# A layer of polynomial attention and a low-rank FFN on eight cores: the running sums of K'V move from GpSimd into the matmuls and VectorE

## What was changed

The K'V sums of a pair now come in four units, one for each group of four own tiles, instead of three units of 6, 5 and 5. A key tile is multiplied once, with its V repeated as the moving operand, into its own slot and all later slots of the group, so that a slot holds the prefix sum within the group; the sum of V is made in the same way with up to four columns of ones. VectorE empties the first unit by two copies and each later unit by two additions that add the last slot of the group before. GpSimd adds nothing any more; it waits for the last unit and makes `msnap` and `pref`. The declared weight of a sum unit is 14 instead of 11.

```diff
--- before.py
+++ after.py
@@ -57,9 +57,7 @@
     out = []
     for g in range(4):
         out += [("kv", 4 * g + i, 16) for i in range(4)]
-        out += [("q", g, 16), ("kt", g, 8)]
-        if g:
-            out.append(("m", g - 1, 11))
+        out += [("q", g, 16), ("kt", g, 8), ("m", g, 14)]
     return out
 
 
@@ -71,7 +69,6 @@
 FILL_STEPS = 63
 ON_ACT = ("kv", "q")
 NU_ACT = sum(k in ON_ACT for k, _, _ in UNITS)
-M_OWN = ((0, 6), (6, 11), (11, 16))
 
 
 def fill_goal(n):
@@ -113,7 +110,7 @@
     b2d = nc.dram_tensor("b2l", [128, D], F32, kind="ExternalInput").ap()
     tril_d = nc.dram_tensor("tril", [128, 2, 128], BF16, kind="ExternalInput").ap()
     ident_d = nc.dram_tensor("ident", [128, 128], BF16, kind="ExternalInput").ap()
-    ones_d = nc.dram_tensor("ones", [128, 1], BF16, kind="ExternalInput").ap()
+    ones_d = nc.dram_tensor("ones", [128, 4], BF16, kind="ExternalInput").ap()
     y_out = nc.dram_tensor("y", [OWNT, D], F32, kind="ExternalOutput").ap()
 
     with contextlib.ExitStack() as stack:
@@ -125,12 +122,13 @@
         pool_av = E_(nc.sbuf_tensor("pool_av", [128, 32768], U8))
         pool_e = E_(nc.sbuf_tensor("pool_e", [128, 18432], U8))
         pool_w = E_(nc.sbuf_tensor("pool_w", [128, 24576], U8))
-        msum = E_(nc.sbuf_tensor("msum", [128, 16, 65], F32))
+        msum = E_(nc.sbuf_tensor("msum", [128, 16, 64], F32))
+        vsum = E_(nc.sbuf_tensor("vsum", [128, 16], F32))
         msnap = [E_(nc.sbuf_tensor(f"msnap{b}", [128, 16, 64], BF16)) for b in range(2)]
         pref = [E_(nc.sbuf_tensor(f"pref{b}", [128, 16], F32)) for b in range(2)]
         tril = E_(nc.sbuf_tensor("tril_sb", [128, 2, 128], BF16))
         ident = E_(nc.sbuf_tensor("ident_sb", [128, 128], BF16))
-        ones = E_(nc.sbuf_tensor("ones_sb", [128, 1], BF16))
+        ones = E_(nc.sbuf_tensor("ones_sb", [128, 4], BF16))
         b1s = E_(nc.sbuf_tensor("b1_sb", [128, DFF // 128], F32))
         epsc = E_(nc.sbuf_tensor("eps_sb", [128, 1], F32))
         stats = E_(nc.sbuf_tensor("stats", [128, 8, 6], F32))
@@ -225,7 +223,6 @@
         s_un = sem("unit_done")
         s_ua = sem("unit_evacuated_act")
         s_ud = sem("unit_evacuated_dve")
-        s_ms = sem("msum_step")
         s_cum = sem("prefix_ready")
         s_qk = sem("scores_done")
         s_e = sem("scores_free")
@@ -350,21 +347,23 @@
                                 j.then_inc(s_un, 1)
                             yield 1
                     else:
-                        j0, j1 = M_OWN[i]
-                        tiles = [t for j in range(j0, j1) for t in ((2 * j - 1, 2 * j) if j else (0,))]
-                        tensor.wait_ge(s_ua, evac_count(p * NU + UNITS.index(("kv", tiles[-1] // 2, 16)), True))
+                        tiles = list(range(max(8 * i - 1, 0), 8 * i + 7))
+                        tensor.wait_ge(s_ua, evac_count(p * NU + UNITS.index(("kv", 4 * i + 3, 16)), True))
                         for n, t in enumerate(tiles):
-                            o = ((t + 1) // 2 - j0) * 65
+                            first = (t + 1) // 2 - 4 * i
+                            own = 4 - first
                             for h in range(2):
-                                mm(ps[h * 64:(h + 1) * 64, bk * 512 + o: bk * 512 + o + 64],
-                                   kv[b][:, t, h * 64:(h + 1) * 64], kv[b][:, t, 128 + h * 64:192 + h * 64],
+                                vt = kv[b][:, t, 128 + h * 64:192 + h * 64]
+                                mm(ps[h * 64:(h + 1) * 64, bk * 512 + first * 64: bk * 512 + 256],
+                                   kv[b][:, t, h * 64:(h + 1) * 64], vt.unsqueeze(1).broadcast_to([128, own, 64]),
                                    n == 0, True, (0, h * 64))
                             for h in range(2):
-                                j = mm(ps[h * 64:(h + 1) * 64, bk * 512 + o + 64: bk * 512 + o + 65],
-                                       kv[b][:, t, 128 + h * 64:192 + h * 64], ones[:, :], False, True, (0, h * 64))
+                                j = mm(ps[h * 64:(h + 1) * 64, bk * 512 + 256 + first: bk * 512 + 260],
+                                       kv[b][:, t, 128 + h * 64:192 + h * 64], ones[:, 0:own],
+                                       False, True, (0, h * 64))
                             if n == len(tiles) - 1:
                                 j.then_inc(s_un, 1)
-                            yield 11 / len(tiles)
+                            yield 14 / len(tiles)
 
             def issue(gen, done, goal):
                 while done + 0.5 < goal:
@@ -621,18 +620,12 @@
             cast_w(1)
             for p in range(NP):
                 b = p % 2
-                for i, (j0, j1) in enumerate(M_OWN):
-                    gpsimd.wait_ge(s_ud, evac_count(p * NU + UNITS.index(("m", i, 11)), False))
-                    for j in range(max(j0, 1), j1):
-                        if j > 1:
-                            gpsimd.wait_ge(s_ms, 15 * p + j - 1)
-                        gpsimd.tensor_add(msum[:, j, :], msum[:, j, :], msum[:, j - 1, :]).then_inc(s_ms, 1)
-                gpsimd.wait_ge(s_ms, 15 * (p + 1))
+                gpsimd.wait_ge(s_ud, evac_count(p * NU + UNITS.index(("m", 3, 14)), False))
                 if p >= 2:
                     gpsimd.wait_ge(s_av, NS * (p - 1))
                     gpsimd.wait_ge(s_ave, 4 * (p - 1))
-                gpsimd.tensor_scalar_mul(msnap[b][:, :, :], msum[:, :, 0:64], M_LIN)
-                gpsimd.tensor_scalar_mul(pref[b][:, :], msum[:, :, 64], PREF_SCALE).then_inc(s_cum, 1)
+                gpsimd.tensor_scalar_mul(msnap[b][:, :, :], msum[:, :, :], M_LIN)
+                gpsimd.tensor_scalar_mul(pref[b][:, :], vsum[:, :], PREF_SCALE).then_inc(s_cum, 1)
                 if p + 2 < NP:
                     cast_w(p + 2)
             for i in range(NTW):
@@ -660,9 +653,17 @@
                 else:
                     if p and i == 0:
                         vector.wait_ge(s_cum, p)
-                    j0, j1 = M_OWN[i]
-                    vector.tensor_copy(msum[:, j0:j1, :].rearrange("p j c -> p (j c)"), bank(bk, 0, 65 * (j1 - j0))
-                                       ).then_inc(s_ud, 1)
+                    m4 = bank(bk, 0, 256).rearrange("p (j c) -> p j c", j=4)
+                    v4 = bank(bk, 256, 260)
+                    if i == 0:
+                        vector.tensor_copy(msum[:, 0:4, :], m4)
+                        vector.tensor_copy(vsum[:, 0:4], v4).then_inc(s_ud, 1)
+                    else:
+                        vector.wait_ge(s_ud, evac_count(p * NU + UNITS.index(("m", i - 1, 14)), False))
+                        vector.tensor_add(msum[:, 4 * i:4 * i + 4, :], m4,
+                                          msum[:, 4 * i - 1, :].unsqueeze(1).broadcast_to([128, 4, 64]))
+                        vector.tensor_add(vsum[:, 4 * i:4 * i + 4], v4,
+                                          vsum[:, 4 * i - 1:4 * i].broadcast_to([128, 4])).then_inc(s_ud, 1)
 
             vector.memset(epsc[:, :], EPS).then_inc(s_eps, 1)
             for k in range(19):
@@ -795,7 +796,7 @@
         "b2l": np.ascontiguousarray(np.broadcast_to(b2, (128, D))),
         "tril": np.ascontiguousarray(tril).astype(ml_dtypes.bfloat16),
         "ident": np.eye(128, dtype=np.float32).astype(ml_dtypes.bfloat16),
-        "ones": np.ones((128, 1), np.float32).astype(ml_dtypes.bfloat16),
+        "ones": np.ones((128, 4), np.float32).astype(ml_dtypes.bfloat16),
     }, own_tiles
 
 
```

## The computation

```python
def polymax(x):
    lin_cond = (x >= -100.0) & (x <= 0)
    lin = where(lin_cond, -0.01 * x + 1.0, 0.0)
    poly = where(x > 0, x ** 2 + 1.0, 0.0)
    return (poly + lin) / 1000.0

def attn(x, W_attn, W_proj):                 # 16 heads of 64
    q, k, v = split(x @ W_attn, 3)           # reshaped to (B, H, T, 64)
    att = (q @ k.T) / 8.0
    att = where(causal, att, -inf)
    return merge_heads(polymax(att) @ v) @ W_proj

def ffn(x, U1, V1, b1, U2, V2, b2):
    return (gelu(x @ U1 @ V1 + b1) @ U2) @ V2 + b2

x = x + attn(layernorm(x), W_attn, W_proj)   # x: (4, 4096, 1024) fp32
x = x + ffn(layernorm(x), ...)
```

## Baseline

| quantity | value |
|---|---|
| time, median of 3 runs | 1170.74 us (1170.19 to 1170.85) |
| the profiled execution | 1170.25 us, span of its slowest core 1168.7 us |
| spans of the eight cores | 1165.1 to 1168.7 us |
| TensorE (PE) busy | 971.4 us, 83% |
| VectorE (DVE) busy | 917.9 us, 79% |
| ScalarE (ACT) busy | 783.5 us, 67% |
| GpSimd (POOL) busy | 301.4 us, 26% |
| of it the additions in `msum` (L629) | 140.3 us, 120 of them |
| the chain that ended last, by engine | PE 58%, DVE 17%, issue 12%, ACT 7%, POOL 2% |

### Profiler output for the unedited kernel

The page is one execution under the profiler, slowest core; times in us unless marked ns, Lnnn a source line. Parts: engine busy times, 40 slices in busy tenths (PEclk is TensorE's granted clock), DMA queues, the critical chain, the costliest instruction groups (busy, mean ns, idle before and its releaser), DMA issues.

```text
span 1168.7 us, 24185 instructions; the slowest of 8 cores (1165.1 to 1168.7 us)
## 1 busy us (share of the span) xinstructions
PE 971.4 (83%) x8288; PEld 502.7 (43%) x8288; DVE 917.9 (79%) x929; ACT 783.5 (67%) x960; POOL 301.4 (26%) x208
## 2 busy tenths in 40 slices
PE   1778998998999899899889999966687597978777
PEld 1655554554554455455455445522122243433333
DVE  4985999999999999999999999999985333334422
ACT  2665887888788788888888878874572234352444
POOL 1005025113412503501431231357600303030300
PEclk9998998999899899999999989985557799989999
DMA  8762200200200100020000000037801100404011
GB/s 251 239 199 56 55 2 1 56 2 2 55 2 2 28 29 2 2 56 2 2 2 2 2 1 2 1 106 231 249 10 37 36 18 1 144 1 126 1 72 73
DMA packets 42628, 63.00 MB, mean 54 GB/s; under 512 B 2064, under 2 KB 31888, under 8 KB 42512
## 3 DMA queue, kind: packets, MB, share of 16 engines
q1 hardware_dynamic: 42512, 61.46, 17.3%
HBM read 53.07 MB, written 8.39 MB: 53 GB/s over the span
## 4 chain that ended last, share of the span: by engine, by line
PE 58%; DVE 17%; issue 12%; ACT 7%; POOL 2%; SPq 1%; DMA 1%; DVEq 0%; ACTq 0%; POOLq 0%
PE ps L308 36%; PE ps L309 20%; DVE pool_e L722 8%; ACT pool_e L571 4%; POOL msum L629 2%; DVE stats L676 2%; PE ps L347 1%; ACT pool_e L602 1%; PE ps L464 1%; DVE pool_e L687 1%; DVE pool_kt L659 1%; SPq L266 1%; ACT pool_e L573 1%; DVE pool_e L717 1%; DVE pool_e L715 1%
## 5 line engine op out<-in xcount | busy, mean ns | idle before, releaser
L722 DVE SCALAR_TENSOR_TENSOR pool_e<-pool_e 128x1024 bf16<-128x1024 bf16 x512 | 638.6, 1295 | 13.0 <-ACT pool_e L571 6.8
L571 ACT ACTIVATE pool_e<-ps 128x1024 bf16<-128x1024 f32 x544 | 530.3, 1027 | 160.6 <-PE ps L309 140.9
L308 PE MATMUL ps<-pool_w,pool_l 128*128 128x256 bf16 (+1 forms) x2112 | 279.1, 283 | 6.3 <-DVE pool_kt L659 5.1
L309 PE MATMUL ps<-pool_e,pool_kv 128*64 128x512 bf16 (+3 forms) x1472 | 221.2, 361 | 74.5 <-DVE pool_e L722 59.7
L629 POOL TENSOR_TENSOR msum<-msum 128x65 f32<-128x65 f32 x120 | 140.3, 1169 | 483.9 <-DVE msum L664 470.0
L308 PEld LDWEIGHTS ps<-pool_w,pool_l 128*128 128x128 bf16 x2112 | 196.2, 99 | 84.4 <-issue 55.3
L309 PE MATMUL ps<-pool_q,pool_kt 64*128 64x512 bf16 (+3 forms) x1472 | 190.5, 352 | 15.3 <-ACT pool_e L573 7.9
L309 PEld LDWEIGHTS ps<-pool_e,pool_kv 128*64 128x64 bf16 x1472 | 76.0, 112 | 194.0 <-issue 189.8
L308 PE MATMUL ps<-pool_e,pool_l 128*128 128x512 bf16 x512 | 122.9, 388 | 33.2 <-ACT pool_e L602 25.9
L602 ACT ACTIVATE pool_e<-ps,b_sb 128x512 bf16<-128x512 f32 x128 | 84.0, 689 | 82.5 <-PE ps L308 82.4
L309 PEld LDWEIGHTS ps<-pool_q,pool_kt 64*128 64x128 bf16 x1472 | 58.0, 97 | 117.2 <-issue 112.5
(11 more groups left out here) (58 smaller groups left out, 702.8 us busy)
## 6 DMA issues: line engine op xcount, KB each, us to landing
pool_av<-x_nat SPq DMA_DIRECT2D x16, 1024.0 KB, 6.1
pool_w<-W_attn SPq DMA_DIRECT2D x24, 512.0 KB, 8.1
pool_kv<-x_nat SPq DMA_DIRECT2D x16, 512.0 KB, 7.5
pool_w<-U SPq DMA_DIRECT2D x10, 512.0 KB, 4.8
pool_w<-V SPq DMA_DIRECT2D x10, 512.0 KB, 4.9
pool_w<-W_proj SPq DMA_DIRECT2D x8, 512.0 KB, 5.0
y<-pool_kt SPq DMA_DIRECT2D x8, 512.0 KB, 3.5
y<-pool_kv SPq DMA_DIRECT2D x8, 512.0 KB, 3.5
```

Source lines behind the costliest of these rows:

```text
L308: return tensor.matmul(o, l, r, skip_group_check=True, start=st, stop=sp)
L309: return tensor.matmul(o, l, r, skip_group_check=True, start=st, stop=sp, tile_position=tp)
L571: j = scalar.activation(eb[N % 4], S, AF.Relu)
L722: vector.scalar_tensor_tensor(g, e, G_LIN, e, ALU.add, ALU.mult).then_inc(s_g, 1)
```

## On the chip

The kernel now needs 4.1% more time.

The changed kernel takes 1218.7 us, the median of four runs; the kernel before takes 1170.8 us beside it. The ratio is 1.0412 (95% interval 1.0398 to 1.0427): 4.1% slower, 48 us. One of the four runs (1264.6 us) was in a slow state and is left out of the ratio. I had forecast 1180.5 us, with 1191 us as the upper end of the range. The way was right, the size was a fifth of the measured one.

What follows compares the result with a forecast made beforehand. The prediction took TensorE to set the pace during projection fill, VectorE close behind and leading where fill is short or light. Terms +9 +3 +2 -4 gave +10 us: 1180.5 us, 8 in 10 between 1169 and 1191.

Steps and rivals of the forecast that it cites:

- The step that failed: Projection fill: declared weight 385 to 408 a pair, 12.95 units a round instead of 12.2; +0.5 us a pair, +3 us.
- TensorE's columns: K'V sum matmuls: moving operand from 64 to on average 160 columns a head; 1.3 us a pair, +9 us.
- the way to the other side: Extra TensorE columns fill existing gaps and VectorE regains its time from POOL: 1166 us; chance of faster 0.15.
- GpSimd's carry: 15 POOL additions a pair before `pref` go: 2 us for TensorE's wait, 2 us for VectorE without POOL.
- VectorE's operations: Emptying the sums: eight small operations instead of three copies; +0.8 us a pair, a third counted, +2 us.

## Afterwards

### Why the prediction was wrong in size

**The main cause, stated outright.** The changed kernel is 48 us slower, and some 29 us of it are a schedule accident, not work: some 18 us TensorE's stands themselves and 11 us a lower granted clock behind ten of them. The fill units take two PSUM banks in turn, so each sum unit must wait until ScalarE has emptied the Q unit two places ahead. Four units of weight 14 instead of three of 11 shift where the units fall among the two-step rounds: in two of four groups the sum unit now begins in the same round in which ScalarE empties Q behind two score passes. TensorE stands 1.85 to 2.15 us in each, 14 times in seven pairs, and ScalarE and VectorE run dry behind it. Spreading the same fill over 65 steps instead of 63 took these waits away and the kernel from 1218.7 to 1188.0 us; the rounds of those two units gave back 28.6 us of it on the slowest cores, 26 us on the mean of the eight. The other way round, giving the old sum units of the kernel before the weight 7 instead of 11, with no work changed, made 21 such waits (38.9 us in all) and took it from 1170.1 to 1200.8 us.

**The step that failed.** The forecast took the new declared weights as a change of the mean: 12.95 units of fill a round instead of 12.2, and sum rounds that hold more steps than they need, together 0.5 us a pair, 3 us. The mean was read rightly: projection rounds went from 2.50 to 2.62 us. It was priced too low: the rounds away from the pair's ends and from those two sum units cost 1.0 us a pair more, 7 us. What the forecast left out is that a weight also decides in which round each unit begins, and so whether what it waits for has been done: a term of nothing for what measured 29 us. This could be worked out from the code before any run: add up the weights, divide by the steps, and note the round of each unit's first matmul and of the emptying that it waits for. Done so, the two fall into one round for two of four units in the changed kernel, for none before and none over 65 steps, and for all three with the old units at weight 7.

**TensorE's columns.** The forecast gave the repeated moving operand 9 us, as if TensorE set the pace where the sums run. It does not. Writing only the tile's own 64 columns took the changed kernel from 1218.7 to 1213.5 us, and one without the waits for Q (sum units of weight 11, fill over 64 steps) from 1191.3 to 1188.2 us. But the part of a pair that holds the sums did not get shorter: 80.9 us with and 81.1 us without the columns in the first case, 77.4 and 77.4 us in the second. In the second, TensorE stands 0.69 us for VectorE behind a first sum unit with and without the columns, and the columns fill such time. The forecast had named this itself as the way to the other side: columns that fill gaps. So the term of 9 us was nothing without the waits for Q, and some 2 us beside them (an estimate from rounds at a like clock). The 3 to 5 us lie in the first six rounds, which hold no sums, and outside the seven pairs, where the cores of one run differ by up to 7 us.

**GpSimd's carry.** The forecast credited only 4 us for taking 15 dependent additions out, because the masked scores come due when `pref` does. That reading was right in its kind: the 5.3 us of waits for `pref` vanished, and the waits of TensorE for the masked scores went from 8.2 to 14.5 us. The credit itself was not measured alone. Busy time on the chain isn't what its removal is worth.

**VectorE's operations.** Forecast 0.8 us a pair more; by the rows four units of 0.418 + 0.152 us are 2.3 us against 1.5 us. As forecast, and small; how much of it reaches the time was not measured.

**What stays open.** Without the waits for Q the changed kernel still takes 18 to 20 us more than before. Of it 12 us (fill over 65 steps) or 17 us (weight 11, 64 steps) lie in the seven pairs, by the mean of the cores. Over 65 steps 10.6 of the 12 us are in the first six rounds of a pair. With GpSimd's additions gone, `msnap` (the scaled copy of the sums) and the weight casts come earlier, beside other steps of VectorE: over 65 steps the first six rounds took 21.0 to 24.0 us where casts lie in them and 19.3 us in the pair without, though in the pairs of 24.0 us one round also ran at a granted clock of 0.50 (4.64 instead of 2.51 us). But beside `msnap` and the casts VectorE's score operations were longer than elsewhere by 14 us in all before and by 20 us with weight 11 and 64 steps (sums over the seven pairs, slowest cores). By that alone GpSimd's new place explains some 6 of the 17 us, and the cause of the rest is not shown. Delaying the casts by six steps did not help (1195.6 instead of 1191.3 us), since they then met the next masked step. A place for the casts away from all masked steps, and `msnap` elsewhere, were not tried.

### What to carry to other kernels

When work of one kind is spread between steps by weights, a new unit or weight is a new schedule: list for each unit the step in which it starts and the step in which the engine that must free its buffer gets to it, before and after, and look for pairs that now fall into one step. Before calling an operation dear, move only the number that places it, and give the old work the new placing; the two runs together tell work from alignment. And an engine made faster moves its next work as well, so ask what that will lie beside.

### What the runs showed of the hardware

What a stand of TensorE costs depends on whether the clock falls behind it. Windows of the changed kernel around one wait for Q, in which TensorE stood from about 359.7 to 361.8 us; the figure behind the engines' busy times is the granted clock:

```profile
358.60:361.80 3.20, 1.15 (x14) 0.56 (x13) 2.85 (x4) 2.43 (x3) 0.00 (x0) 1.00 0.00 0
361.80:364.30 2.50, 2.48 (x16) 0.86 (x16) 1.50 (x2) 0.19 (x1) 0.00 (x0) 0.51 0.03 7
```

After TensorE had stood 2.07 us the granted clock was 0.51 for the next 2.5 us, close to the lower of its two levels (1.2 of 2.4 GHz), and the four scores matmuls took 1.04 us instead of 0.60. Three rounds from the start of this one, the same three a pair later, behind a stand of the same length, and the same three over 65 steps, where there is no stand:

```profile
358.60:368.94 10.34, 8.27 (x82) 4.23 (x81) 7.98 (x10) 6.43 (x8) 0.00 (x0) 0.83 0.01 2
461.32:470.41 9.09, 6.93 (x82) 3.74 (x82) 7.64 (x10) 6.36 (x8) 0.00 (x0) 1.00 0.01 2
347.52:355.18 7.66, 7.13 (x78) 3.59 (x76) 7.41 (x8) 6.57 (x8) 0.00 (x0) 1.00 0.01 2
```

Where the clock held, the stand of 2.07 us cost 1.4 us; where it fell, 2.7 us. On this core it fell behind 10 of the 14 stands, on the eight cores behind 57 of 112. So of the 29 us some 18 are the stands at full clock and 11 the slower clock behind them. Why it fell behind some of them and not behind others is not shown.

GpSimd casts beside VectorE operations with two operands from SBUF doubled these, in the run over 65 steps: 0.69 to 1.34 and 1.52 us. The Trainium skill, page "SBUF — State Buffer", section "Who interferes with whom", says that a VectorE instruction with two SBUF inputs contends with a GpSimd instruction that reads SBUF; the rows here agree.
